# LSTM rough steps: VectorE multiplies i by g of unit half Y before it adds the new state of unit half X

### What is the reference?

```python
def step(carry, inp):
    h, c = carry
    z_in, m = inp
    z = z_in + h @ U
    i, f, g, o = jnp.split(z, 4, axis=-1)
    i, f, o = sigmoid(i), sigmoid(f), sigmoid(o)
    g = jnp.tanh(g)
    c_new = f * c + i * g
    h_new = o * jnp.tanh(c_new)
    h = jnp.where(m2, h_new, h)
    c = jnp.where(m2, c_new, c)
    return ((h, c), h)
...
mask = jnp.any(inputs != MASK_VALUE, axis=-1)
x = _lstm_layer(inputs, mask, W0, U0, b0)      # 128 -> 256 units
latent = _lstm_layer(x, mask, W1, U1, b1)      # 256 -> 128 units
```

### What was edited?

In the rough steps of both passes `admit(Y)` is called before `cell(X)`; the exact steps keep the old order. No instruction is added or removed, and what each waits for is as before.

```diff
@@ first_pass, VectorE
                     forget(X, s)
                     admit(X, s)
                     forget(Y, s)
+                    admit(Y, s)
                     cell(X, s)
-                    admit(Y, s)
                     cell(Y, s)
                     output(X, s)
                     output(Y, s)
@@ one_pass, VectorE
                     if j is not None:
                         admit(X, j)
                         forget(Y, j)
-                        cell(X, j)
+                        if j >= exact:
+                            cell(X, j)
                         admit(Y, j)
+                        if j < exact:
+                            cell(X, j)
                         keep_o(X, j)
                         cell(Y, j)
                         keep_o(Y, j)
```

### What did one profiled run look like?

How to read it: one execution, slowest core, us unless ns; L and a number is a source line. 1 busy time by engine, 2 the same in 40 slices (tenths; PEclk the granted TensorE clock), 3 DMA queues, 4 the chain that set the end, 5 groups by cost and what they waited for, 6 DMA issues and landing times. The chain is left out here.

```text
span 1469.8 us, 81565 instructions; the slowest of 8 cores (1466.2 to 1469.8 us)
## 1 busy us (share of the span) xinstructions
PE 1297.8 (88%) x33871; PEld 1239.5 (84%) x33871; DVE 1209.2 (82%) x6218; ACT 994.2 (68%) x4679; POOL 103.8 (7%) x238
## 2 busy tenths in 40 slices
PE   5588877588888899989999999999857999999998
PEld 4566656478888899989999999999746999999997
DVE  6599865489877788878888888888859999999998
ACT  4588865366645555545555555555449999999997
POOL 4133200000000000000000000000011111111100
PEclk9799875599999999989999999999969999999999
DMA  8200000222300000000000000000004000000000
GB/s 157 58 6 6 5 2 2 60 89 90 94 22 4 4 5 4 5 4 4 5 5 5 5 5 5 5 5 5 4 19 132 6 6 3 6 7 6 5 3 5
DMA packets 36731, 32.00 MB, mean 22 GB/s; under 512 B 3129, under 2 KB 31239, under 8 KB 36301
## 3 DMA queue, kind: packets, MB, share of 16 engines
q1 hardware_dynamic: 36350, 26.66, 7.2%
HBM read 25.70 MB, written 0.95 MB: 18 GB/s over the span
## 5 line engine op out<-in xcount | busy, mean ns | idle before, releaser
L758 PE MATMUL zX<-hist,u 128*128 128x64 f16 x5376 | 261.0, 194 | 39.3 <-DVE hist L961 34.2
L1423 ACT ACTIVATE hid<-pH,b1c 128x115 f32<-128x115 f32 x1024 | 274.3, 366 | 13.3 <-PE pH L1351 9.9
L758 PE MATMUL zY<-hist,u 128*128 128x64 f16 x5376 | 261.9, 193 | 0.0
L758 PEld LDWEIGHTS zX<-hist,u 128*128 128x128 f16 x5376 | 201.4, 98 | 50.1 <-DVE hist L961 44.6
L758 PEld LDWEIGHTS zY<-hist,u 128*128 128x128 f16 x5376 | 204.2, 98 | 0.0
L1600 DVE TENSOR_TENSOR hidp<-hid,hidp 128x460 f16<-128x460 f32 x256 | 161.6, 631 | 8.7 <-ACT hidp L1428 8.4
L758 PE MATMUL zZ<-hist,w 128*128 128x64 f16 x3720 | 147.6, 193 | 0.0
L758 PE MATMUL zX<-XN,w 128*128 128x64 f16 x2772 | 140.8, 194 | 3.6 <-issue 3.6
L758 PE MATMUL zY<-XN,w 128*128 128x64 f16 x2772 | 140.8, 194 | 0.0
L970 DVE TENSOR_TENSOR hist<-state,hist 128x64 f16<-128x64 f32 x599 | 132.6, 221 | 8.0 <-issue 0.3
L758 PE MATMUL zX<-RHS,bw 128*128 128x64 f16 x924 | 127.0, 194 | 10.1 <-issue 10.1
(11 more groups left out here) (229 smaller groups left out, 3694.8 us busy)
## 6 DMA issues: line engine op xcount, KB each, us to landing
stage<-in_L_ffn_W SPq DMA_DIRECT2D x32, 512.0 KB, 4.7
own<-x SPq DMA_DIRECT2D x115, 4.0 KB
room<-in_rows SPq DMA_DIRECT2D x2, 800.0 KB
room<-in_rows SPq DMA_DIRECT2D x4, 384.0 KB
stage<-in_L_attn_W SPq DMA_DIRECT2D x2, 512.0 KB, 7.8
stage<-in_L_attn_U SPq DMA_DIRECT2D x1, 1024.0 KB, 9.5
room<-in_patches SPq DMA_DIRECT2D x1, 612.5 KB
room<-in_rows SPq DMA_DIRECT2D x4, 128.0 KB
```

The source lines that it names most:

```text
L758: return pe.matmul(out, weights, moving, start=start, stop=stop, skip_group_check=True)
L1423: ins = nc.scalar.activation(hid[:, n % DEPTH, c, :], pH[n % DEPTH][:, c * TT:(c + 1) * TT], ACT.Relu, bias=b1c[:, n, c:c + 1])
```

### How fast was the old version?

| what | value |
|---|---|
| median of 3 runs | 1472.84 us (1472.68 to 1473.86) |
| the profiled execution's own time | 1471.92 us |
| its span, slowest of 8 cores | 1469.8 us (the cores 1466.2 to 1469.8) |
| TensorE matmul busy | 1297.8 us (88%) |
| VectorE busy | 1209.2 us (82%) |
| ScalarE busy | 994.2 us (68%) |
| mean granted TensorE clock of the cores | 0.946 to 0.954 |
| first pass of the LSTM, by the slices | about 50 to 270 us |

### Faster or slower?

The kernel now needs 0.72% less time.

The changed kernel takes 1463.34 us (median of 6 runs) where the kernel before takes 1473.35 us (6 runs): a ratio of 0.9928, 95% interval 0.9913 to 0.9942, or about 10 us less. The forecast was 1463.6 us. In some executions of every kernel the cores of one die run longer at a lower granted clock; the medians include them and the ratios do not, and where most executions of a kernel were such, the times of the others are given.

The account below looks back on a forecast made before the run. The prediction took a chain of waits from engine to engine, not a busy engine, as the bound in the rough steps. Gains of 6.8, 1.4 and 1.0 us made 9.2 us, so 1463.6 us, range 1457 to 1468 us.

Parts of the forecast that it names:

- The main cause: VectorE, rough steps: cell(X) fills the wait of cell(Y) for admit(Y), 0.25 against 0.14 us; state Y comes 0.11 us earlier.
- X's delay hides: TensorE, rough steps: state X comes 0.14 us later, mostly hidden because TensorE sits idle until state Y arrives.
- The gain at full clock, 0.11 us a step: First pass at full clock: the whole 0.11 us is gained in each of 62 steps, 6.8 us.
- The gain at half clock, 0.05 us a step: First pass at half clock: idle 0.16 us, four loads 0.24 us, so about 0.05 us is left; 28 steps, 1.4 us.
- 28 steps at half clock: First pass, core 1: half clock from 205 to 270 us at 2.6 us a step, about 28 of 90 steps.
- a clock that stays high longer: TensorE's clock may stay high longer than before, for up to 7 us more gain; no separate chance given.
- The second pass, 1.0 us from nine rough steps: Second pass: its 9 rough steps gain 1.0 us together; the exact steps keep their order.
- The sum: Whole kernel: 6.8 us, 1.4 us and 1.0 us make 9.2 us less, so 1463.6 us.

### Why was the prediction right, and where a term was off?

**The main cause.** In the old order `cell(Y)`, the sum that makes the new cell state of Y, waited on VectorE for the product i*g made by the instruction just ahead of it: 0.25 us from start to start, where independent instructions follow each other in 0.13 to 0.15 us. The change puts `cell(X)`, the same sum for X, into that hole. State Y, the last of the two states that TensorE waits for in a step, comes about 0.11 us earlier. The two runs that show it put one unread multiplication ahead of `cell(Y)`. In the old order, where the hole is, it was free (ratio 0.9994, 0.9971 to 1.0017). In the new order, where there is none, it took the whole gain back (ratio 1.0013, 1.0002 to 1.0024, against 0.9928 for the change), with the product of Y still early and the sum of X still late. These runs were on another chip than the run of the change; each ratio is to the kernel before.

The Trainium skill bears on this in VectorE: DVE Perf Modes. Its section Rules for kernel authors advises for chained instructions to "Minimize op *count*, not sems", and its section The DRAIN you can't avoid has the next instruction wait for an empty pipe, and says too that one that is not held back starts earlier. This trace agrees with the last part only: independent instructions of 0.22 us start 0.14 us apart, and a dependent one 0.25 us. Here 90 more instructions in the right slot cost nothing and the same number of instructions in another order saved 10 us.

**X's delay hides.** The prediction said that state X would come 0.14 us later and that TensorE would hardly notice, as it waits for state Y anyway. Shown, with an unread multiplication in both orders: two kernels with `cell(Y)` at the same place, 0.83 us behind the step's first VectorE instruction, but `cell(X)` at 0.43 and 0.56 us, had steps of 2.36 and 2.37 us at full clock and of 2.61 us both at half.

**The gain at full clock, 0.11 us a step.** Right in size. Steps 5 to 55 of the first pass went from 125.77 to 120.44 us on the mean of the cores, 0.107 us a step, and a plain full-clock step from 2.35 to 2.24 us. The count was too high: the sum took 62 such steps, but the first five, which contain a wait for weights, gained nothing (28.85 and 28.94 us).

**The gain at half clock, 0.05 us a step.** Right for the steps that stayed at half clock: 2.60 to 2.55 us. The reason given was that the four loads for state X, 0.24 us there, would end later than state Y arrives. That fits the trace of the changed kernel, where 8 loads run through in 0.45 us with no wait between the fours.

**28 steps at half clock: this term was off.** The working behind it, 65 us at 2.6 us a step, gives 25 steps; with those that cross a switch of the clock the trace of the kernel before has 28. The sum kept the clock as it was. But in the last 34 steps of the first pass, where it had stayed at half for some 65 us, it now goes back and forth: 0.69 and 0.74 on average in two windows that had 0.50. Of these 34 steps 24.4 ran wholly at half clock before and 13.1 after, and 9.5 took under 2.5 us before and 20.5 after (mean of the cores). They gained 4.1 us. By the forecast's own prices, 9.5 x 0.11 + 24.5 x 0.05, the order alone gives 2.3 us, so an estimated 1.8 us came from the clock. The prediction named a clock that stays high longer as the way to a larger gain, of up to 7 us, and gave it no share in the sum. The Trainium skill, in TensorE: Matmul & The Clock Gate, section Part 1, lists two states of the clock, 1.2 and 2.4 GHz. The trace agrees: in the last 34 steps of the changed kernel the granted share is 0.50 or 1.00 at each moment, plain steps are 2.55 or 2.24 us long, and most of those between (2.38 to 2.41 us) straddle a switch.

**Could the clock be the main cause?** No. With 12 spare matmuls a step, which held the clock at full in both orders, the new order was still 9.2 us faster (1458.98 against 1468.02 and 1468.32 us), and the last 34 steps gained 3.5 us.

**The second pass, 1.0 us from nine rough steps: probably too much.** Those steps went from 26.07 to 25.01 us on the mean of the cores, which looks like the forecast. But with the clock held in the first pass they took 23.36 us in the old order and 23.56 us in the new, and with the unread multiplication in the first pass 26.06 and 25.79 us. The last seven of the nine gained 0.5 to 0.6 us in all three pairs (17.64 to 17.02, 17.56 to 17.04, 17.61 to 16.99 us): the plain steps among them shortened from 2.47 to 2.36 us, and the step that leads over to the exact ones grew, from 2.94 to 3.00 us. The first two vary from core to core by more than the gain, so agreement of the total with 1.0 us is in part luck.

**The sum.** 6.8 + 1.4 + 1.0 = 9.2 us was forecast and 10 us measured, inside the range. That the two are so close is in part luck too, as errors cancel. In the first pass 8.2 us were forecast and 9.4 came: nothing in the first five steps, but about 1.8 us (estimated) from a clock that the sum had left alone. The last step and hand-over gave 0.5 us that no term had, and the rest of the program, which was left out of the sum, took 0.7 us more.

### What carries over to other kernels?

Where two dependent instructions stand back to back on one engine and a chain of waits runs through the second, look for the distance of their starts against that of independent ones: 0.25 against 0.14 us here. Here a ready instruction of the same length, whose own result is waited for less, went between them for almost nothing, and its delay was hidden because its reader waits for the other result anyway. Price such a swap stage by stage and at each level of TensorE's clock, and ask whether shorter steps will move the clock too.

### What was unexpected of the hardware?

More matmuls made the kernel faster. 12 matmuls a step of no use, in the old order, brought it from 1477.17 to 1468.02 and 1468.32 us: the clock rose from 0.50 to 1.00 in the last part of the first pass, its last 34 steps took 79.97 us where the kernel before had 86.33 us, and the nine rough steps of the second pass 23.36 us where it had 26.07 us (both of before measured on the other chip; on the same chip, the old order with the unread multiplication on VectorE took 86.66 and 26.06 us). TensorE had idle time in each step to take them: with them its full-clock steps were 2.35 us long, as they were without. With the new order on top it is 1458.98 us.

And a small shift was enough to change the clock. With the same instructions and steps shortened by 0.05 to 0.11 us, a clock that had gone to half and stayed there for some 65 us came back to full again and again: of the time of the last 34 steps 76% was at half clock before and 52% after (mean of the cores). What decides this was not measured.
